# TensorE's row loop written out, the other engines' loops kept

## What was changed

In `rows`, TensorE alone takes a new branch: all rows from -3 to 66 are written out in the program, each with constant counts, in place of the loop. The other engines go on as before. TensorE's call hands over `nc.tensor`, so that the branch can tell it.

```diff
             def one(t):
                 row(Row(t // PERIOD, t % PERIOD), stats1=0 <= t + 3 < H, spread1=0 <= t + 2 < H, ln1=0 <= t + 1 < H,
                     gates=0 <= t < H, tokens=0 <= t - 1 < H, ln2=0 <= t - 2 < H, late=0 <= t - 3 < H, t=t)
+            if engine is nc.tensor:
+                for t in range(-LEAD, H + 3):
+                    one(t)
+                return
             for t in range(-LEAD, PERIOD):
                 one(t)
             with engine.Fori(1, H // PERIOD - 1) as i:
...
-            rows(pe, row)
+            rows(nc.tensor, row)
```

## What the kernel has to compute

```python
def step(carry, z_row):                 # one of 64 rows, in order
    h, c = carry
    z = z_row + conv1x3(h, W_ss) + b_ss   # z_row: masked 1x3 convolution of layernorm(x)
    i_g, f_g, o_g = sigmoid(z[:, 0:3 * hid])   # one third each
    g = tanh(z[:, 3 * hid:])
    c = f_g * c + i_g * g
    h = o_g * tanh(c)
    return (h, c), h
x = x + row_lstm(layernorm_channels(x))
t = tokens(x)                           # (16, 4096, 128)
Wx = batchnorm(layernorm(t) @ W)
yt = sigmoid(Wx[t] + yt @ V.T)          # 4096 steps in order
x = from_tokens(t + ys)
```

## The kernel as it stood

| what | before |
|---|---|
| time, median of 3 runs | 1888.55 us (1887.13 to 1888.72) |
| the profiled execution's own time | 1883.04 us |
| its span | 1881.3 us |
| mean granted TensorE clock | 0.947 |
| PE busy | 1657.9 us (88%) |
| DVE, ACT, POOL busy | 1234.6, 1286.5, 1302.5 us (66, 68, 69%) |
| first and last start of a gate product (L391) | 49.7 and 1604.7 us |
| chain that ended last, PE's share | 83% |

### Profiler output for the unedited kernel

The page is one execution under the profiler, slowest core; times in us unless marked ns, Lnnn a source line. Parts: engine busy times, 40 slices in busy tenths (PEclk is TensorE's granted clock), DMA queues, the critical chain, the costliest instruction groups (busy, mean ns, idle before and its releaser), DMA issues.

```text
span 1881.3 us, 41791 instructions
## 1 busy us (share of the span) xinstructions
PE 1657.9 (88%) x13820; PEld 1427.1 (76%) x13820; DVE 1234.6 (66%) x4010; ACT 1286.5 (68%) x2242; POOL 1302.5 (69%) x595
## 2 busy tenths in 40 slices
PE   0899999999999999999999999999999999297860
PEld 0788788887878787878787878788787888185650
DVE  5577667676767676767676767767676776396770
ACT  1777777676767676767676777767676777296760
POOL 3788878787878787878788887878787887300110
PEclk9999999999999999999999999999999999698985
DMA  3456656565656565646666565656566654559999
GB/s 120 169 197 214 217 192 215 172 215 197 211 191 218 176 213 183 231 162 216 206 211 212 184 216 184 211 188 216 174 211 211 211 189 144 202 198 250 219 208 198
DMA packets 318253, 374.11 MB, mean 199 GB/s; under 512 B 46480, under 2 KB 268048, under 8 KB 301072
## 3 DMA queue, kind: packets, MB, share of 16 engines
q1 hardware_dynamic: 300432, 336.69, 52.6%
q0 software_dynamic: 16512, 33.55, 9.8%
q10 hardware_dynamic: 1152, 1.45, 0.2%
HBM read 223.75 MB, written 135.32 MB: 191 GB/s over the span
## 4 chain that ended last, share of the span: by engine, by line
PE 83%; DMA 5%; issue 3%; DVE 3%; POOL 1%; ACT 1%; ACTq 0%; DVEq 0%; POOLq 0%; SPq 0%
PE gate_ps L391 54%; PE s_ps L369 18%; PE q_ps L416 4%; PE gate_ps L449 4%; PE p_ps L404 3%; DMA out<-slices 2%; DVE gate_ps L883 1%; DMA wx_scratch<-slices 1%; PE p_ps L449 1%; DMA slices<-wx_scratch 1%; DMA slices<-stats_scratch 0%; POOL slices L654 0%; ACT gate_ps L572 0%; ACT slices L627 0%; DMA slices<-w_ss 0%
## 5 line engine op out<-in xcount | busy, mean ns | idle before, releaser
L391 PE MATMUL gate_ps<-slices 128*128 128x256 f16 x9120 | 1133.5, 276 | 57.4 <-issue 52.0
L391 PEld LDWEIGHTS gate_ps<-slices 128*128 128x128 f16 x9120 | 902.3, 99 | 201.6 <-issue 55.8
L369 PE MATMUL s_ps<-slices 128*128 128x256 f16 x3048 | 425.6, 277 | 42.1 <-POOL slices L689 42.1
L659 POOL TENSOR_TENSOR slices<-slices 128x1024 f32<-128x1024 f32 x128 | 301.6, 2356 | 147.1 <-DMA slices<-stats_scratch 147.1
L583 ACT ACTIVATE gate_ps<-gate_ps,extra 128x512 f32<-128x512 f32 x384 | 286.8, 747 | 132.2 <-PE gate_ps L391 132.2
L369 PEld LDWEIGHTS s_ps<-slices 128*128 128x128 f16 x3048 | 302.9, 99 | 82.1 <-issue 43.0
L661 POOL TENSOR_TENSOR slices<-slices 128x1024 f32<-128x1024 f32 x128 | 301.7, 2357 | 10.0
L654 POOL TENSOR_TENSOR slices<-slices 128x16 f32<-128x16 f32 x67 | 194.3, 2901 | 164.0 <-DVE slices L793 157.0
L572 ACT COPY gate_ps<-s_ps 128x512 f32<-128x512 f32 x512 | 287.7, 562 | 9.1 <-PE s_ps L369 8.9
L809 DVE TENSOR_TENSOR gate_ps<-gate_ps,extra 128x512 f32<-128x512 f32 x128 | 89.5, 700 | 156.6 <-ACT gate_ps L583 156.6
L804 DVE TENSOR_TENSOR extra<-gate_ps,extra 128x512 f32<-128x512 f32 x128 | 88.5, 692 | 119.6 <-ACT gate_ps L583 119.4
(11 more groups left out here) (90 smaller groups left out, 1956.5 us busy)
## 6 DMA issues: line engine op xcount, KB each, us to landing
slices<-stats_scratch SPq DMA_DIRECT2D x128, 1024.0 KB, 4.9
slices<-xt SPq DMA_DIRECT2D x64, 512.0 KB, 7.5
slices<-x SPq DMA_DIRECT2D x64, 512.0 KB, 3.7
out<-slices SPq DMA_DIRECT2D x64, 512.0 KB, 4.8
x_scratch<-slices SPq DMA_DIRECT2D x64, 512.0 KB, 5.7
wx_scratch<-slices SPq DMA_DIRECT2D x128, 256.0 KB, 4.8
out<-slices POOLq DMA_DIRECT2D x8, 4096.0 KB, 45.6
slices<-wx_scratch SPq DMA_DIRECT2D x4, 4096.0 KB, 12.1
```

The lines of the kernel that those rows point to most:

```text
L369: last = nc.tensor.matmul(s_ps[k % 2][:, 0:HALF].rearrange("c (j b) -> c j b", b=GB), w, v, start=(n == 0), stop=(n == len(parts) - 1))
L391: last = nc.tensor.matmul(pairs(gate_ps[k][:, :], q), w, v, start=False, stop=(n == len(steps) - 1), skip_group_check=True)
L659: nc.gpsimd.tensor_tensor(normed[ln], shape(src), shape(bc[ln][:, 1, :]), ALU.subtract).then_inc(centred[ln], 1)
```

## Forecast, written ahead of the run

TensorE was taken to set the pace, stopped only by its loop's turns. From 1888.5 us, 14 turns at 5.9 us took off 83 us and GpSimd gave back 3 us: 1808 us, between 1798 and 1838, 0.93 for faster.

## On the chip

The kernel now needs 4.5% less time.

| what | before | after |
|---|---|---|
| time, median | 1887.84 us (4 runs) | 1803.21 us (4 runs, 1802.97 to 1803.48) |
| ratio, 95% interval | | 0.9553 [0.9537, 0.957] |
| the profiled execution: time, span | 1883.04, 1881.3 us | 1803.19, 1801.5 us |
| mean granted TensorE clock | 0.947 | 0.963 |
| first and last start of a gate product (its matmul; the weight load starts up to 0.1 us earlier) | 49.8, 1604.8 us | 50.7, 1525.8 us |

The medians differ by 84.6 us, the two traces' spans by 79.8 us; the runs of before spread more (1881 to 1889 us, over all runs in this study) than those of after. Seven later runs of before have a median of 1882.87 us, which is 79.7 us above after.

The account below looks back on a forecast made before the run.

Parts of the forecast that it names:

- TensorE sets the pace and stops only at the turn: In TensorE's row loop: it waits for no other engine between two turns; 14 waits on issue, 52.0 us in all.
- The stop, read as instructions that are not at hand: At TensorE's loop turn: no engine releases it, so instructions after the jump back are not at hand; 3.7 us each.
- Straight code is fetched fast enough: TensorE's written-out rows: fetching in sequence keeps up, as a turn's four rows already run without a stop; nothing added.
- The strongest way to slower: TensorE's 56 straight rows not fetched ahead, a stop every row: 247 us more, 2136 us; slower had chance 0.04.
- The slow clock after the stop: TensorE after each turn's stop: granted clock 0.64 in the next 5 us, some 2.2 us a turn around the stop.
- The sum: Whole kernel: 14 turns at 5.9 us (stop 3.7, slow clock 2.2) save 83 us; 1888.5 - 83 + 3 = 1808 us.
- The 1.7 us read from the window of 5 us: After one TensorE stop: 32 matmuls start in 5 us instead of 48; the 16 missing are 1.7 us.
- Some 3 us given back because GpSimd is next in line: TensorE's rows: without stops GpSimd cannot catch up, so late transfers of statistics may hold TensorE now and then; 3 us.
- The margin read off before: GpSimd's row, from its power to the end of its differences: 21.8 us of the 23.15 us a row takes.

## Looking back

### Why the prediction was right

The main cause: TensorE's loop of four rows a turn stopped it at each of its 13 jumps back until a packet of instructions had been fetched, because the head of the body was no longer at hand, and 12 of the 13 stops were followed by a slow clock. With the rows written out there is no such jump. The 13 jumps cost 81.3 us in the trace of before (on average 4.0 us of stop and 2.3 us beyond it); after the change TensorE's rows follow each other every 23.15 us without a break, and the span is 79.8 us shorter.

**TensorE sets the pace and stops only at the turn: right.** Within a turn of before a row took 23.15 us, and 23.15 us is what nearly every row takes after the change. No other engine's pace came to the fore.

**The stop, read as instructions that are not at hand: right, and now shown.** The wait list alone could not tell it from other readings, as "issue" names no cause. Three readings were possible: the jump as such, the counts from a register, or the fetch. The trace of before has the fetch in each stop: a packet of instructions starts after TensorE has stopped, and TensorE goes on 1.6 to 1.8 us after it has landed. With loops of eight rows a turn on TensorE (6 jumps) the kernel took 1838.9 us, 6.0 us for each jump; so neither the register counts, which are made in every row, nor the length of the body sets the price. With two rows a turn (27 jumps) it took 1803.5 us, the same as written out; 18 packets of instructions were fetched on the main instruction queue instead of 105, and none between 200 and 1440 us, where the loop runs. A jump whose target is still held costs nothing visible; one whose target is not held costs the stop. Before the change 138 packets were fetched, 33 more than written out: 2.5 for each of the 13 jumps, which fits instructions fetched ahead past the jump and then not used; that last reading is only argued.

From the packets one can estimate the sizes: 87 packets of 16.4 KB less for 54 rows less in the program is 26 KB a row, so 53 KB for two rows, which are held, and 106 KB for four, which are not. Where between them the limit lies was not tried. The Trainium skill (Runtime: NRT & Kernel Launch, section Instruction fetch mechanics) says that a taken branch to a target outside the present window of two pages of 16 KiB forces a fetch. The trace agrees on the fetch (one packet in each stop of 4.0 us) and on the size of a packet (16.4 KB), but not on the window, since the two-row body of some 53 KB, by the estimate above, was jumped over 27 times without a stop and without a packet.

**Straight code is fetched fast enough: right.** The strongest way to slower was a stop in every row of the straight code, 2136 us. There is not one in 56 rows. The four rows of a turn without a stop had shown it beforehand.

**The slow clock after the stop: right as a term, and a consequence of the stop.** With the rows written out and stops made of an empty little loop, a stop of 1.4 us left the clock at 1.00 and cost 0.2 us at most beyond itself, and stops of 5 to 20 us cost 1.7 to 3.1 us more than themselves, with the clock down to 0.50. No far jump is needed for it. That the stops of 4.0 us drew their 2.3 us after them in the same way is argued from these two sides, as no stop of that length was made. It did not happen every time: after the last of the 13 stops, 3.7 us long, the clock stayed at 1.00 and the excess was 0.6 us, while stops of the same length at other turns cost 2.7 and 2.8 us more.

**The sum: right by small errors that cancel.** It took 14 turns at 5.9 us, 83 us. There were 13 jumps, not 14, since the last stop is listed in two parts and a loop of 14 turns jumps back 13 times; and one cost 6.25 us, because the mean stop is 4.0 us rather than 3.7 (51.75 us over 13, not 52.0 over 14) and the rest is 2.3 us, not 2.2. The product is 81.3 us. The 1.7 us read from the window of 5 us was too little for that turn: its stop had ended at 628.20 us, and the window began at 630 us.

```profile
628.20 4.02 PE L391 MATMUL gate_ps<-slices 128*128 128x256 f16 x18 [3.71 <-issue]
```

**Some 3 us given back because GpSimd is next in line: it was 0.7 us.** GpSimd did lose its time to catch up: its power (the small operation of 2.9 us in each row) waited 157.0 us in all for VectorE before the change and 75.9 us after it, and the transfers of statistics landed in 6.0 us instead of 4.9. But TensorE waited for it in the rows only once more, for 0.2 us, and the excess of all its rows over 23.15 us is 0.7 us. The margin read off before was 1.4 us a row (21.8 of 23.15 us). GpSimd's own work took less than 21.8 us, since a wait for a transfer lies within it; how much of that wait was margin was not tried.

```profile
675.18 2.35 POOL L659 TENSOR_TENSOR slices<-slices 128x1024 f32<-128x1024 f32 x1 [1.59 <-DMA slices<-stats_scratch]
```

So the saving was forecast as 83 - 3 = 80 us and was 79.8 us in the traces. That it came so close is in part luck: one jump too many, a price 0.35 us too low and some 2 us too much given back. The 5 us between the forecast of 1808 us and the 1803.2 us measured come from the starting point. The forecast began at 1888.5 us, the median of three runs of a kernel whose runs in this study went from 1881 to 1889 us; the profiled run of before took 1883.0 us, and 79.8 us less is 1803.2 us.

### What to carry to other kernels

A wait on issue that comes back at the period of a loop can be the price of its far jump; packets of instructions fetched within those waits tell. Count the loop's jumps (one fewer than its turns), and measure the price as the distance of one recurring instruction across the jump less the distance within a turn, so that a slow clock behind the stop is in it. Writing the rows out was one cure here; a body short enough to stay held was another, with the same time (1803.5 us) and far fewer instructions to fetch, while a longer body (eight rows, 1838.9 us) only made the stops rarer. Look also at whether straight stretches run without a stop, which tells beforehand whether written-out code will be fed.

### What the runs showed of the hardware

- A jump back to a body of some 53 KB (an estimate from packets) cost TensorE nothing that could be seen in 27 jumps, and the instruction queue fetched nothing meanwhile. A jump back to one of some 106 KB or 211 KB cost a stop of 4.0 or 4.2 us, with one packet of 16.4 KB landing in each stop, 1.6 to 1.8 us before it ended. Between these two lengths the price did not grow with the body.
- An empty turn of a loop on TensorE, with one no-op in it, took 0.37 us. At the jumps of the loop over slices the waits on issue were 0.4 us at most.
- TensorE's granted clock fell to 0.50, the lower of its two levels, at every stop of 5 us and more that empty turns made, and came back by itself; the cost beyond the stop was 1.7 to 3.1 us and did not depend on the stop's length. A stop of 1.4 us left the clock at 1.00. Of the 13 stops of 3.7 to 4.5 us before the change, twelve were followed by a lower clock and cost 1.8 to 2.8 us beyond themselves. One, of 3.7 us, was not, and cost 0.6 us.
